# Another order of combines, attention results and norms in the tail of a two-layer transformer kernel

## The chip, the core and the metric

The kernel runs on one core of one Trainium2 chip. Its engines are TensorE (PE, matmuls; PEld are its weight loads), VectorE (DVE), ScalarE (ACT), GpSimd (POOL) and SyncE (SP, which only issues DMAs). Each works through its own queue of instructions in program order, and they wait for each other through semaphores. The metric is the time of one execution in device microseconds.

## The reference

Four sublayers follow each other on x of shape (4, 256, 128), each added to x:

```
x = x + xattn0(ctx, layernorm(x))     # 16 heads, keys from 512 context and 256 own rows
x = x + ffn0(layernorm(x))            # 32 experts, top 4 per token, capacity 160, and a shared one
x = x + xattn1(layernorm(x), ctx)     # one head: relu scores / sqrt(128) + mask, no softmax, relu of the result
x = x + ffn1(layernorm(x))            # 32 experts computed for all tokens, weights of the top 8 of sigmoid(logits)
```

The change lies between the end of ffn0 and the end of ffn1. There, ffn0's routed result is the sum over four experts for each token:

```
gathered = out_e[flat_e, minimum(pos, capacity - 1)]
contrib  = gathered * (flat_g * keep)[:, None]
routed   = zeros.at[tok].add(contrib)
```

The second attention and the second FFN are

```
scores = relu(einsum('bqe,bke->bqk', qp, kp));  logits = scores / sqrt(dk) + mask
out    = relu(einsum('bqk,bke->bqe', logits, vp))
aff    = sigmoid(x @ Wr + br);  top_v, top_i = top_k(aff, 8)        # weights of the experts
gate = silu(x @ Wg[e] + bg[e]);  up = x @ Wu[e] + bu[e];  down = (gate * up) @ Wd[e] + bd[e]
```

## The kernel before

The 1024 tokens lie in SBUF as 8 tiles of 128 (x_tok), two tiles for each of the four batches. All of the order around the change is written out by hand, engine by engine, and waits are on semaphores that count steps.

When the last of the 32 experts has been stored in HBM (slots_out), GpSimd issues 32 indirect DMAs, gather(t, k), four for each tile, in the loop at line 563; each brings one chosen expert's row of every token of the tile. Among these gathers stand ln_pow(k, b) calls: for norm k and batch b GpSimd waits for ln_stats[k], then computes rstd as (variance + eps) to the power -0.5 in two instructions (lines 497 and 498). Norm 1 is that ahead of the attention, norm 2 that ahead of the FFN.

VectorE's combine_tile(i) (line 1628) waits for a tile's four gathers and adds them to x_tok, weighted by gate, with four instructions. stats(k, b) (lines 1495 and 1498) are the mean and variance of a batch's two tiles, and layernorm(k, b) (line 1340) normalises them into h_tok. For batches 2 and 3 GpSimd has a layernorm of its own (line 554), and it also adds the attention mask for them: add_mask(b) (line 561), after ScalarE's relu_scores1(b).

A batch's attention goes: turn1 (transposes of h_tok, line 948), keep_hT, queries1 (line 919), keep_queries1, scores1 (line 929), relu_scores1 (line 1267), add_mask, weigh1 (line 939), attended1 (line 1647, VectorE: relu of the result, added to x_tok), then stats(2, b), ln_pow(2, b), layernorm(2, b), turn2 (line 954), keep_hT, route1 (line 962), logits (line 1654, adds the router's bias). For a half of the tokens (two batches) follow exp_logits (line 1273, ScalarE, with a load of its table ahead) and choose(h) (from line 1662, VectorE: the top 8 and the weights), then turn_weights (lines 972 and 978) on TensorE.

The second FFN is done for the two halves in turn, as 2 x 17 units v, the shared expert first (unit 0) and then 16 pairs of experts. In a unit TensorE runs up1(v) (two matmuls for the gate, line 995, and two upward ones, line 1000), down1(v - 1) (line 1008), what else the unit holds, and spread(v) (line 1020, the pair's weights spread over rows). ScalarE runs silu1(v) (line 1291), and VectorE gated(v): a first product (line 1700) that reads the upward matmul, and a second one (line 1706) that reads the spread. The upward matmul of unit v waits for the first product of unit v - 1, and down1(v) for the second product of unit v. Beside units of the early half stand the attention and routing steps of batches 2 and 3, in ladders of `if v == ...` that TensorE, ScalarE and VectorE each have. choose(0) runs ahead of gated(0), and so ahead of all of the units' VectorE work.

On GpSimd the order behind the gathers is ln_pow(1, 2), layernorm(1, 2), add_mask(2), ln_pow(1, 3), layernorm(1, 3), ln_pow(2, 2), layernorm(2, 2), add_mask(3), ln_pow(2, 3), layernorm(2, 3).

Of the kernel before, what the change touches and what calls it, by code (L numbers as in the profile page):

```python
# [15 lines left out]
def build(nc, A, out):  # L16
# [34 lines left out]
    with ctx:  # L51
# [353 lines left out]
        def _(pool):  # L405
# [157 lines left out]
            for i in range(XT * K0):  # L563
                gather(i // K0, i % K0)
                if i == 10:
                    ln_pow(1, 0)
                if i == 18:
                    ln_pow(1, 1)
                if i == 27:
                    ln_pow(2, 0)  # L570
                if i == 30:
                    ln_pow(2, 1)
            ln_pow(1, 2)
            layernorm(1, 2)
# [11 lines left out]
        def _(pe):  # L586
# [330 lines left out]
            def queries1(b):  # L917
                pe.wait_ge(ln_evac[1], b + 1)
                t.matmul(PS[:, 4, S:2 * S], w_kqv1[:, 0, :], hT[:, b * S:(b + 1) * S], start=True, stop=True) \
                    .then_inc(qp_filled, 1)  # L920
# [12 lines left out]
            def weigh1(b):  # L933
                pe.wait_ge(s2_masked, 2 * b + 2)
                if b > 1:
                    pe.wait_ge(logits_ready, b)
                for qt in range(QT):
                    for kt in range(CTB):
                        last = t.matmul(PS[:, B1_BANK[b], qt * D:(qt + 1) * D], lg[b % 2][:, kt, qt * P:(qt + 1) * P],
                                        vp[:, b * CTB + kt, :], start=(kt == 0), stop=(kt == CTB - 1))  # L940
                last.then_inc(o2_filled, 1)
# [94 lines left out]
            for v in range(2 * UNITS):  # L1036
                up1(v)
                if v:
                    down1(v - 1)
                if v == 0:  # L1040
                    turn_weights(0)
                if v == 2:
                    turn1(2)
                if v == 3:
                    queries1(2)
                if v == 4:
                    scores1(2)
                if v == 6:
                    weigh1(2)
                    turn1(3)  # L1050
                if v == 7:
                    queries1(3)
                if v == 8:
                    scores1(3)
                if v == 9:
                    turn2(2)
                if v == 10:
                    route1(2)
                if v == 11:
                    weigh1(3)  # L1060
                if v == 13:
                    turn2(3)
                if v == 14:
                    route1(3)
                if v == UNITS:
                    turn_weights(1)
                if v % UNITS == 1:
                    biases(v // UNITS)
                if v % UNITS:
                    spread(v)  # L1070
# [4 lines left out]
        def _(act):  # L1075
# [226 lines left out]
            for v in range(2 * UNITS):  # L1302
                silu1(v)
                if v == 0:
                    keep_weights(0)
                if v == 2:
                    keep_hT(1, 2, PS[:, 4, 0:S])
                if v == 3:
                    keep_queries1(2)
                if v == 4:  # L1310
                    relu_scores1(2)
                if v == 6:
                    keep_hT(1, 3, PS[:, 4, 0:S])
                if v == 7:
                    keep_queries1(3)
                if v == 8:
                    relu_scores1(3)
                if v == 9:
                    keep_hT(2, 2, PS[:, B1_BANK[2], S:2 * S])
                if v == 13:  # L1320
                    keep_hT(2, 3, PS[:, B1_BANK[3], S:2 * S])
                if v == 14:
                    exp_logits(1)
                if v == UNITS:
                    keep_weights(1)
# [3 lines left out]
        def _(dve):  # L1329
# [393 lines left out]
            add_mask(1)  # L1723
            attended1(0)
            stats(2, 0)
            layernorm(2, 0)
            attended1(1)
            stats(2, 1)
            combine_tile(4)
            layernorm(2, 1)  # L1730
            logits(0)
            logits(1)
            combine_tile(5)
            stats(1, 2)
            for _ in choose(0):
                pass

            chosen = choose(1)
            for v in range(2 * UNITS):
                gated(v)  # L1740
                if v == 1:
                    combine_tile(6)
                if v == 2:
                    combine_tile(7)
                    stats(1, 3)
                if v == 6:
                    attended1(2)
                    stats(2, 2)
                if v == 10:
                    logits(2)  # L1750
                if v == 11:
                    attended1(3)
                    stats(2, 3)
                if v == 14:
                    logits(3)
                if 15 <= v <= 17:
                    for _ in range(2 if v < 17 else 1):
                        next(chosen)
                if UNITS + 1 <= v <= UNITS + 4:
                    finish(0, v - UNITS - 1)  # L1760
# [19 lines left out]
```

## Time and profile before

| | us |
|---|---|
| median of 3 runs | 781.25 (780.23 to 783.11) |
| the profiled execution | 784.89 |
| its span on the core | 782.00 |
| TensorE busy | 670.8 (86%) |
| GpSimd from the first gather of ffn0's result | 604.67 |
| choose(0) starts | 657.00 |
| the first matmul of FFN unit 1 starts | 663.05 |

Times in the rows are microseconds from the start of the span. A row of the order of time has the start, the duration, the engine, the line of the kernel, the instruction and what it writes and reads by the program's names; neighbouring instructions of one kind are merged (x4), and the duration is then that of all of them. In brackets stands the idle time of the engine just before, and who ended it. Several buffers lie over older ones, so w_qkv, actT, oT or pT in a row can hold data of the FFN or the routing. PEclk is the clock granted to TensorE, 1.00 for 2.4 GHz and 0.50 for 1.2 GHz.

### The profile page before, as it was taken

What the parts mean: (1) busy time and instruction counts of PE and PEld (TensorE: products, weight loads), DVE (VectorE), ACT (ScalarE), POOL (GpSimd) and SP (SyncE); (2) the same over time, 40 slices, a digit from 0 to 9 for tenths busy, and PEclk for the clock granted to TensorE, in tenths of its full rate; (3) what the DMA queues carried; (4) which work ended last, traced back from release to release, by engine and by line L of the source; (5) the groups of instructions that cost most, each with busy time, mean ns of one, the idle gap of its engine ahead of it and who ended that gap; (6) DMA issues with size and microseconds to landing.
All of it is one profiled execution on the core that took longest, in us unless ns stands there. A gap on an engine that the chain in (4) does not pass through costs nothing.

```text
span 782.0 us, 13387 instructions
## 1 busy us (share of the span) xinstructions
PE 670.8 (86%) x4935; PEld 500.6 (64%) x4935; DVE 489.3 (63%) x859; ACT 353.4 (45%) x671; POOL 400.6 (51%) x402
## 2 busy tenths in 40 slices
PE   2668999999999999999998973949997164999997
PEld 1556777777777777777775851649997052676564
DVE  5737888888888888888887467002433235545554
ACT  1336776766767767668665121203332012333221
POOL 4457677686686776866864172760000774221000
PEclk9569999999999999999999985768999556999999
DMA  9800000000000000000000050125762620000000
GB/s 274 243 1 2 2 1 1 2 1 2 2 1 3 1 1 2 1 2 1 1 2 1 1 160 13 37 76 152 213 180 60 166 70 17 1 1 1 10 5 13
DMA packets 55770, 33.64 MB, mean 43 GB/s; under 512 B 13825, under 2 KB 54264, under 8 KB 55578
## 3 DMA queue, kind: packets, MB, share of 16 engines
q1 hardware_dynamic: 51722, 28.53, 13.0%
q0 software_dynamic: 2048, 3.28, 1.5%
q10 hardware_dynamic: 1936, 0.99, 0.5%
q8 instruction: 39, 0.64, 0.3%
q14 instruction: 25, 0.20, 0.1%
HBM read 25.83 MB, written 7.86 MB: 43 GB/s over the span
## 4 chain that ended last, share of the span: by engine, by line
PE 69%; POOL 9%; DVE 8%; issue 6%; DMA 4%; ACT 1%; SPq 1%; POOLq 0%; DVEq 0%; ACTq 0%
PE PS L633 14%; PE PS L735 11%; PE PS L720 10%; PE PS L995 4%; PE PS L1008 4%; PE PS L1000 4%; PE PS L670 4%; PE PS L713 3%; PE PS L889 3%; POOL slots_in L535 3%; PE PS L689 3%; PE PS L899 2%; POOL oT L544 2%; PE PS L804 2%; PE PS L739 2%
## 5 line engine op out<-in xcount | busy, mean ns | idle before, releaser
L1450 DVE TENSOR_REDUCE negm<-PS 128x1 bf16<-128x768 f32 x128 | 116.8, 955 | 26.8 <-PE PS L689 26.8
L633 PEld LDWEIGHTS PS<-w_qkv,actT 128*128 128x128 f32 x896 | 108.0, 196 | 23.9 <-issue 23.9
L633 PE MATMUL PS<-w_qkv,actT 128*128 128x128 f32 x896 | 120.1, 287 | 2.9 <-DVE actT L1403 2.9
L465 POOL TENSOR_TENSOR rk<-ssm,neg_half 128x8 f32<-128x8 f32 x64 | 106.5, 1664 | 5.3
L720 PE MATMUL PS<-kqT 64*128 64x256 f32 x768 | 99.3, 378 | 0.0
L735 PE MATMUL PS<-pT,v_cur 128*64 128x256 f32 x768 | 89.9, 383 | 0.6 <-issue 0.6
L1163 ACT ACTIVATE pT<-PS 128x512 f32<-128x512 f32 x64 | 34.7, 594 | 109.7 <-PE PS L720 109.7
L1161 ACT ACTIVATE pT<-PS,mask_bias 128x512 f32<-128x512 f32 x128 | 80.5, 679 | 8.0 <-PE PS L720 5.6
L468 POOL TENSOR_TENSOR kn<-kq_raw,rk 128x512 f32<-128x512 f32 x64 | 78.5, 1227 | 5.0
L720 PEld LDWEIGHTS PS<-kqT 64*128 64x128 f32 x768 | 74.3, 190 | 9.5
L544 POOL DMA_INDIRECT oT<-slots_out,dest_out x32 | 33.3, 1040 | 88.9 <-DMA slots_out<-actT 79.9
L735 PEld LDWEIGHTS PS<-pT,v_cur 128*64 128x64 f32 x768 | 52.6, 137 | 33.4 <-issue 10.6
L463 POOL TENSOR_SCALAR ssm<-ss 128x8 f32<-128x8 f32 x64 | 16.5, 258 | 95.5 <-DVE ss L1440 92.8
L1415 DVE CAST kqTb<-kqT 128x1024 bf16<-128x1024 f32 x32 | 39.6, 1236 | 38.8 <-ACT kqT L1148 38.8
L1458 DVE RECIPROCAL rcT<-PS 128x256 f32<-128x256 f32 x32 | 56.0, 1749 | 6.6 <-PE PS L739 6.6
L1291 ACT ACTIVATE w_qkv<-PS,vec 128x512 f32<-128x512 f32 (+1 forms) x34 | 23.4, 687 | 60.0 <-PE PS L995 59.9
L1440 DVE TENSOR_REDUCE ss<-kq_sq 128x8 f32<-128x512 f32 x64 | 43.5, 679 | 9.0 <-ACT kq_sq L1136 9.0
L1700 DVE SCALAR_TENSOR_TENSOR w_qkv<-PS,vec,w_qkv 128x512 f32<-128x512 f32 (+1 forms) x34 | 25.4, 747 | 33.6 <-PE PS L1000 27.0
L478 POOL TENSOR_TENSOR p_sum<-pT 128x512 f32<-128x512 f32 x32 | 41.1, 1286 | 9.1 <-ACT pT L1161 9.1
L481 POOL TENSOR_TENSOR p_sum<-p_sum,pT 128x512 f32<-128x512 f32 x32 | 40.6, 1270 | 5.5 <-ACT pT L1161 1.2
L1602 DVE TENSOR_TENSOR actT<-actT,PS 128x320 f32<-128x320 f32 x32 | 15.6, 486 | 44.2 <-ACT actT L1245 44.2
L535 POOL DMA_INDIRECT slots_in<-h_tok,dest_in x32 | 31.4, 982 | 22.3 <-DVE dest_in L1581 12.9
(241 smaller groups left out, 1254.5 us busy)
## 6 DMA issues: line engine op xcount, KB each, us to landing
slots_in<-zero_row SPq DMA_DIRECT2D x1, 2560.0 KB, 11.3
w_qkv<-slots_in SPq DMA_DIRECT2D x32, 80.0 KB, 2.2
slots_out<-actT SPq DMA_DIRECT2D x32, 80.0 KB, 2.0
w_g<-in_L_ffn_wg SPq DMA_DIRECT2D x16, 128.0 KB, 2.8
w_u<-in_L_ffn_wu SPq DMA_DIRECT2D x16, 128.0 KB, 2.9
oT<-in_L_ffn_wg SPq DMA_DIRECT2D x16, 128.0 KB, 2.5
oT<-in_L_ffn_wu SPq DMA_DIRECT2D x16, 128.0 KB, 2.5
pT<-in_L_ffn_wd SPq DMA_DIRECT2D x16, 128.0 KB, 2.8
```

The lines of the kernel that those rows point to most:

```text
L465: link(g.tensor_tensor(rk[:, 8 * j:8 * j + 8], ssm[:, 8 * j:8 * j + 8], neg_half[:, 0:8], ALU.pow))
L468: g.tensor_tensor(kn[:, 4 * j:4 * j + 4, :].rearrange("p t (h d) -> p t h d", h=2), kq_raw[:, 4 * j:4 * j + 4, :].rearrange("p t (h d) -> ...
L478: g.tensor_tensor(acc, pT[:, (6 * m + 0) % P_RING, :, :], pT[:, (6 * m + 1) % P_RING, :, :], ALU.add).then_inc(pool_added, 1)
L535: g.indirect_dma_start(out=slots_in[:, :], out_offset=bass.IndirectOffsetOnAxis(ap=dest_in[:, t, k:k + 1], axis=0), in_=h_tok[:, t, :], in ...
L544: g.indirect_dma_start(out=yg[:, t, k, :], out_offset=None, in_=slots_out[:, :], in_offset=bass.IndirectOffsetOnAxis(ap=dest_out[:, t, k:k ...
L633: last = t.matmul(PS[:, bank, i * P:(i + 1) * P], actT[:, m // HP, tile_i * P:(tile_i + 1) * P], w_qkv[:, a, cols], start=True, stop=True)
L720: last = t.matmul(PS[:, E_BANK + h, c * S:(c + 1) * S], kqT[m % 2][rows, col:col + P], kqT[m % 2][rows, NKEY:NKEY + S], start=False, stop= ...
L735: t.matmul(PS[h * DH:(h + 1) * DH, O_BANK, 0:S], v_cur[m % 2][:, c, h, :], pT[:, (6 * m + c) % P_RING, h, :], start=(c == 0), stop=(c == K ...
L1161: ins = s_.activation(pT[:, (6 * m + tile_i) % P_RING, :, :], src, ACT.Exp, bias=mask_bias[:, col:col + 1])
L1440: v_.tensor_reduce(ss[:, 8 * j:8 * j + 8], kq_sq[:, 4 * j:4 * j + 4, :].rearrange("p t (h d) -> p (t h) d", h=2), AX.X, ALU.add) \
L1450: v_.tensor_reduce(negm[:, i, h:h + 1], PS[:, M_BANK + 2 * h:M_BANK + 2 * h + 2, 0:NKEY // 2], AX.XY, ALU.max, negate=True).then_inc(m_rea ...
L1458: v_.reciprocal(rcT[:, :], PS[:, O_BANK, S:2 * S]).then_inc(rc_done, 1)
```

## The change

On VectorE, combine_tile(4) and combine_tile(5) with stats(1, 2) leave their places in the early half's chain. Tiles 4 to 7 are now combined behind gated(0) to gated(3), one in each unit, with stats(1, 2) in unit 1 and stats(1, 3) in unit 3 (was unit 2). attended1(1) and stats(2, 1) now stand ahead of layernorm(2, 0). On GpSimd, ln_pow(2, 0) and ln_pow(2, 1) both follow gather 26; gathers 27 to 31 follow them. On TensorE and ScalarE the steps of batch 2 move by one unit (turn1 to unit 3, queries1 to 4, scores1 to 5, weigh1 to 7), with attended1(2) and stats(2, 2) in unit 7; those of batch 3 keep their units. In unit 7 weigh1(2) stands ahead of queries1(3). Work and data are the same.

```diff
--- before.py
+++ after.py
@@ -566,9 +566,8 @@
                     ln_pow(1, 0)
                 if i == 18:
                     ln_pow(1, 1)
-                if i == 27:
+                if i == 26:
                     ln_pow(2, 0)
-                if i == 30:
                     ln_pow(2, 1)
             ln_pow(1, 2)
             layernorm(1, 2)
@@ -1039,16 +1038,16 @@
                     down1(v - 1)
                 if v == 0:
                     turn_weights(0)
-                if v == 2:
+                if v == 3:
                     turn1(2)
-                if v == 3:
+                if v == 4:
                     queries1(2)
-                if v == 4:
+                if v == 5:
                     scores1(2)
                 if v == 6:
-                    weigh1(2)
                     turn1(3)
                 if v == 7:
+                    weigh1(2)
                     queries1(3)
                 if v == 8:
                     scores1(3)
@@ -1303,11 +1302,11 @@
                 silu1(v)
                 if v == 0:
                     keep_weights(0)
-                if v == 2:
+                if v == 3:
                     keep_hT(1, 2, PS[:, 4, 0:S])
-                if v == 3:
+                if v == 4:
                     keep_queries1(2)
-                if v == 4:
+                if v == 5:
                     relu_scores1(2)
                 if v == 6:
                     keep_hT(1, 3, PS[:, 4, 0:S])
@@ -1723,27 +1722,23 @@
             add_mask(1)
             attended1(0)
             stats(2, 0)
-            layernorm(2, 0)
             attended1(1)
             stats(2, 1)
-            combine_tile(4)
+            layernorm(2, 0)
             layernorm(2, 1)
             logits(0)
             logits(1)
-            combine_tile(5)
-            stats(1, 2)
             for _ in choose(0):
                 pass
 
             chosen = choose(1)
             for v in range(2 * UNITS):
                 gated(v)
-                if v == 1:
-                    combine_tile(6)
-                if v == 2:
-                    combine_tile(7)
-                    stats(1, 3)
-                if v == 6:
+                if v <= 3:
+                    combine_tile(4 + v)
+                if v == 1 or v == 3:
+                    stats(1, 2 + v // 2)
+                if v == 7:
                     attended1(2)
                     stats(2, 2)
                 if v == 10:
```

## Rows read from the trace of the kernel before

**Rows 1.** The page: the span, and its first part, busy us and shares of each engine.

```profile
span 782.0 us, 13387 instructions
...
PE 670.8 (86%) x4935; PEld 500.6 (64%) x4935; DVE 489.3 (63%) x859; ACT 353.4 (45%) x671; POOL 400.6 (51%) x402
```

**Rows 2.** Order of time (start us, us, engine, line); first TensorE, then all engines.

```profile
640.30 4.93 PE L939 MATMUL PS<-vp,actT 128*128 128x128 f32 x32
...
643.48 0.42 DVE L1647 SCALAR_TENSOR_TENSOR x_tok<-PS,x_tok 128x256 f32<-128x256 f32 x1 [1.61 <-PE PS L939]
...
646.98 0.41 DVE L1647 SCALAR_TENSOR_TENSOR x_tok<-PS,x_tok 128x256 f32<-128x256 f32 x1
...
647.95 0.25 DVE L1498 BATCH_NORM_AGGREGATE mv<-st 128x2 f32<-128x6 f32 x2
...
650.82 0.72 POOL L498 TENSOR_TENSOR rstd<-ve,neg_half 128x2 f32<-128x2 f32 x1
651.65 0.60 DVE L1340 TENSOR_SCALAR h_tok<-x_tok,mv,rstd 128x128 f32<-128x128 f32 x2 [2.06 <-POOL rstd L498]
...
652.31 0.69 PE L954 MATMUL PS<-ident,h_tok 128*128 128x128 f32 x2 [3.59 <-DVE h_tok L1340]
```

**Rows 3.** The same view, the routing of the early half and choose(0).

```profile
648.12 0.60 PE L962 MATMUL PS<-w_r,hT 128*128 128x32 f32 x4 [0.56 <-ACT hT L1207]
...
653.43 1.28 ACT L1273 ACT_TABLE_LOAD   x1
...
654.63 0.23 DVE L1654 TENSOR_TENSOR pT<-PS,br_b 128x64 f32<-128x64 f32 x1 [2.25 <-PE PS L962]
654.78 1.50 DVE L1628 SCALAR_TENSOR_TENSOR x_tok<-oT,gate,x_tok 128x128 f32<-128x128 f32 x4
654.89 0.31 ACT L1273 ACTIVATE pT<-pT 128x128 f32<-128x128 f32 x1 [0.17 <-DVE pT L1654]
...
657.00 0.20 DVE L1662 TENSOR_SCALAR pT<-pT 128x128 f32<-128x128 f32 x1
```

**Rows 4.** The same view: statistics, GpSimd's norm, a combine and a unit's start.

```profile
656.84 0.25 DVE L1498 BATCH_NORM_AGGREGATE mv<-st 128x2 f32<-128x6 f32 x2
...
658.31 1.61 POOL L554 TENSOR_SCALAR h_tok<-x_tok,mv,rstd 128x128 f32<-128x128 f32 x2
...
669.79 1.51 DVE L1628 SCALAR_TENSOR_TENSOR x_tok<-oT,gate,x_tok 128x128 f32<-128x128 f32 x4
...
671.96 1.02 PE L995 MATMUL PS<-hT,w_g 128*128 128x512 f32 x2
```

**Rows 5.** The same view of TensorE alone, units 4 to 6.

```profile
677.83 1.89 PE L929 MATMUL PS<-actT,kpT 128*128 128x256 f32 x8
...
679.78 1.02 PE L995 MATMUL PS<-hT,w_g 128*128 128x512 f32 x2
...
681.50 1.05 PE L1008 MATMUL PS<-w_u,w_qkv 128*128 128x128 f32 x8
682.39 0.38 PE L1020 MATMUL PS<-v_cur,kq_sq 96*128 96x512 bf16 x1
682.61 1.02 PE L995 MATMUL PS<-hT,w_g 128*128 128x512 f32 x2
...
687.01 0.38 PE L948 MATMUL PS<-ident,h_tok 128*128 128x128 f32 x2
```

**Rows 6.** The same view of GpSimd alone: the mask's addition and the norm behind it.

```profile
679.58 2.50 POOL L561 TENSOR_TENSOR actT<-actT,ff0T 128x512 f32<-128x512 f32 x2 [19.66 <-ACT actT L1267]
...
683.18 1.59 POOL L554 TENSOR_SCALAR h_tok<-x_tok,mv,rstd 128x128 f32<-128x128 f32 x2
```

**Rows 7.** Busy us of each engine by stretch, with the granted clock (PEclk).

```profile
core 0: us, PE busy (x) PEld busy (x) DVE busy (x) ACT busy (x) POOL busy (x), PEclk, DMA share, GB/s
576.40:579.20 2.80, 1.54 (x15) 1.31 (x14) 0.09 (x1) 0.44 (x1) 0.00 (x0) 1.00 0.51 136
...
725.40:727.60 2.20, 0.62 (x4) 0.36 (x4) 2.03 (x7) 0.59 (x1) 0.00 (x0) 1.00 0.00 0
728.00:731.60 3.60, 3.60 (x7) 1.07 (x6) 0.06 (x1) 1.28 (x2) 0.00 (x0) 0.53 0.00 0
```

## The prediction

> **What bounds the kernel now.** I read the page first [rows 1]: 782.00 us of span, TensorE busy for 670.8 of them. The change touches only what follows the 32 experts of layer 0, so I went on to the order of time from 640 us. It falls into two stretches that are bound differently. Up to about 663 us it is a chain of small hand-overs: VectorE takes an attention result and its statistics, GpSimd the root, VectorE normalises, TensorE turns and routes, ScalarE takes the exponential, VectorE runs choose(0) [rows 2, 3]. TensorE mostly waits there. From 663 us, when unit 1 of layer 1's FFN starts, TensorE works nearly without a gap: units follow each other back to back, and a unit with nothing added takes 682.61 - 679.78 = 2.83 us [rows 5]. A microsecond saved ahead of unit 1 therefore shortens the kernel, and in the unit stretch only what makes TensorE wait costs anything.
>
> **The early half starts sooner.** I walk the chain. attended1(0) starts at 643.48 when weigh1(0) is done; the block of both weigh1 began at 640.30 and took 4.93 us, so weigh1(1) ends at 645.23 [rows 2]. Before, attended1(1) sat behind layernorm(2, 0) on VectorE, and ended its statistics at 647.95 + 0.25 = 648.20; GpSimd then still had gathers queued and took up the root only to end it at 650.82 + 0.72 = 651.54, and layernorm(2, 1) starts at 651.65 [rows 2].
> Changed: attended1(1) starts at about 645.30. From its start to the end of its statistics were 647.95 + 0.25 - 646.98 = 1.22 us [rows 2], so they end at 646.5. From the end of statistics to the end of the root it takes 1.1 us: stats(1, 2) end at 656.84 + 0.25 = 657.09, and GpSimd's norm, which starts 0.1 behind its root, starts at 658.31 [rows 4]. GpSimd is free for it, because ln_pow(2, 1) now stands ahead of gathers 27 to 31. Root at 647.65, layernorm(2, 1) at 647.7 instead of 651.65: 3.95 us sooner. Here the next thing is late: route1(0) starts at 648.12 and takes 0.60 [rows 3], and turn2(1) stands behind it, so it starts at 648.7 instead of 652.31: 3.6 sooner. From there the old distance to logits(1) is 654.63 - 652.31 = 2.32, at most 0.4 less if TensorE is still at its upper clock. More than that can't be had, as the table load for the exponential starts when ScalarE has kept hT, at 653.43, takes 1.28, and ended 0.18 before the exponential of 654.89 [rows 3]. So the exponential moves by 3.6 to 3.9; I take 3.85.
> Then choose(0): the exponential ended at 654.89 + 0.31 = 655.20, but choose(0) began at 657.00, since combine_tile(5) and stats(1, 2) stood in the way from 654.78 [rows 3]. These leave; with 0.07 for the hand-over the gain is 657.00 - 655.27 = 1.73. combine_tile(4) stood under the wait for the root and was free; it goes without a gain. Sum: choose(0), and with it unit 1 and all later units, start 3.85 + 1.73 = 5.58 us sooner, between 5.3 and 5.8.
> Gathers 27 to 31 now follow the roots: 27 from about 647.8, and at 1.3 us each the last is issued by 654.3 (before, the last stood behind the root of 650.82). Their first user is combine_tile(6), in unit 2, at about 668 in the changed kernel: some 10 us of cover. SP's queue is passed by nothing.
>
> **What the units pay.** I keep the old times for the units and subtract 5.58 at the end. combine_tile(4) in unit 0 lies in VectorE's idle time. In unit 1 combine_tile(5) with stats(1, 2) takes the place that combine_tile(6) had, from 669.79 [rows 4]. The pair took 656.84 + 0.25 - 654.78 = 2.31 before [rows 3, 4], so the statistics end at 672.10, and gated(2) starts at about 672.05 and ends its first product, 0.75 long, at 672.8. The upward matmul of unit 3 waits for that product: it would be due at 671.96 [rows 4] - 0.21 (turn1 has left unit 2) + 0.86 (half of the 1.72 of the two pairs) = 672.61, and starts near 673.0, with the weights loaded. That costs 0.4. The turn in unit 3 is then due at 673.0 + 0.86 + 0.89 (down1, 682.39 - 681.50 [rows 5]) = 674.75. Its norm comes from GpSimd: from the end of statistics to the end of the norm are 658.31 + 1.61 - 657.09 = 2.83 [rows 4], hence 674.93, seen at 675.0. Another 0.25. Together 0.65; bounds 0 (if the low clock lasts longer here, TensorE is later and hides both) and 1.2.
> In units 3 and 4 the combines delay gated(4) to 679.3, where the matmul that waits is due at 679.56: free, by 0.2.
> Now the item that the change of order brings. scores1(2) moves to unit 5 and weigh1(2) to unit 7, but turn1(3) stays in unit 6. turn1(3) needs layernorm(1, 3), and on GpSimd's queue this stands behind add_mask(2), which needs the scores. The chain from scores1(2) to that norm is read from before: 677.83 to 683.18 + 1.59 = 684.77, with 0.06 to hand over 7.0 us [rows 5, 6]; 2.5 of it is add_mask(2) itself [rows 6]. Before, TensorE had 687.01 - 677.83 = 9.18 us of own work in that time [rows 5], so the wait was covered by 2.2. Changed, between the start of scores1(2) and turn1(3) lie 1.95 for the scores and the spread (679.78 - 677.83), 1.72 for the two matmul pairs of unit 6 (681.50 - 679.78) and 0.89 for down1(5) (682.39 - 681.50): 4.56 [rows 5]. TensorE waits 7.0 - 4.56 = 2.44 us at turn1(3). Behind it stand spread(6), all of unit 7 with weigh1(2), and ScalarE's keep_hT; nothing of TensorE's can pass it. It isn't won back, since the later units were bound by TensorE's own work. Bounds 1.9 and 3.0.
> The moved matmuls themselves cost nothing: the same ones run in other units. turn2(2) in unit 9 keeps about 2 us of slack, since attended1(2) goes to unit 7, one unit later, and its norm had 5 us.
>
> **The clock.** In the second half TensorE was busy for only 0.62 of 2.20 us from 725.4 and ran at half clock (1.2 of 2.4 GHz) right after: granted clock 0.53 over 728.0 to 731.6, fully busy, so 3.6 x 0.47 = 1.69 us lost [rows 7]. A wait of 2.44 us with nothing in it is like that. Against it stands a short wait in the expert loop that lost no clock (granted 1.00 over 576.4 to 579.2, busy 1.54 of 2.80 us) [rows 7]. Bounds 0 and 3.4, twice the row; I take the row, 1.7.
> Sum: -5.58 + 0.65 + 2.44 + 1.69 = -0.80 us. The profiled execution took 784.89 (2.89 around the span), the median of the three runs is 781.25; I apply the difference to the median: 780.5.
> One rule speaks against the change. The Trainium skill, "SBUF — State Buffer", says of its single rule for the shared port pair that a VectorE operation with two SBUF inputs and a GpSimd operation that reads SBUF exclude each other for the whole instruction. combine_tile(6) would then run beside GpSimd's layernorm(1, 2), and by the page the turn in unit 3 would come up to 1.5 us later (the time of one combine), the sum +0.7. No row of before has these two side by side.
>
> **The rivals.** (a) The waits come as said, but TensorE keeps its clock at 1.0: -5.58 + 0.65 + 2.44 = -2.5, 778.8. For it: the wait is flanked by dense work, where 725.4 was preceded by half-empty units. (b) The wait at turn1(3) isn't there, because the norm comes in time: -5.58 + 0.65 = -4.9, 776.3. Against it: GpSimd's order is in the code, and each link has a row. (c) Slower: the clock falls at turn1(3) and stays at half. A microsecond there costs half a microsecond, and -2.5 is used up when it lasts over 5.0 us; with twice the row's loss, 3.4, the sum is +0.9, 782.2, and every further low stretch adds 1.7. For it: the wait's end and the work behind it may again be judged too thin. Against it: units 7 and 8 hold the most extra matmuls. (d) The change doesn't do what it says: attended1(1) doesn't get ahead and only the 1.73 of choose(0) is won, while the costs remain: -1.73 + 0.65 + 2.44 + 1.69 = +3.05, 784.3. Against it: weigh1(1)'s end lies 1.75 before the old attended1(1) at 646.98.
>
> **How the numbers follow.** Forecast 0.44, (a) 0.28, (b) 0.09, (c) 0.13, (d) 0.06. A wait at another place of the second half can also go or come with the clock, which puts about 1 us on each case. The range holds the forecast and (a) whole and most of (c): 777.2 to 783.2; left out are most of (b), (d), and the far end of (c). About 0.5% or 3.9 us is what a measurement of this kernel can tell from no change. Below 777.3 lie (b) and a little of (a): 0.13. Above 785.2 lie ends of (c) and (d): 0.04. Within: 0.83.
>
> **What would show it.** layernorm(2, 1) 3.9 us sooner and right after the root; choose(0) starting within 0.1 us of the exponential, near 651.4; the first matmul of unit 1 near 657.5; a wait of VectorE's product ahead of unit 3's upward matmul, 0.4; TensorE idle for 2.4 us ahead of turn1(3), near 681 to 683, released by GpSimd's norm; the granted clock in the microseconds after it. Wrong would be the sum if turn1(3) doesn't wait, if the exponential is held by something other than route1(1) and the table load, or if the clock falls at other places than before.

## The result, and the profile after

The changed kernel takes 777.73 us (median of 5 executions, 776.58 to 778.10) where the kernel before takes 781.25 (780.23 to 783.92): 3.5 us less by the medians. The ratio that is estimated from all executions is 0.994 (95% interval 0.992 to 0.9959), which is 4.7 us less (6.3 to 3.2). The forecast was 0.8 us less. The time lies within the range of 777.2 to 783.2, close to its lower end. The direction was right, the size short by 2.7 us or more.

Below is the page of the changed kernel: span, busy time of each engine, and TensorE's granted clock in 40 slices. Its span is 5.9 us shorter than before [rows 1], while the medians differ by 3.5: the pair of profiled executions overstates the gain.

```profile
span 776.1 us, 13386 instructions
...
PE 669.0 (86%) x4935; PEld 499.6 (64%) x4935; DVE 489.8 (63%) x859; ACT 353.5 (46%) x671; POOL 400.1 (52%) x402
...
PEclk9969999999999999999999985767999658999999
```

The chain of the early half, in order of time; it answers to [rows 2, 3].

```profile
641.66 0.42 DVE L1646 SCALAR_TENSOR_TENSOR x_tok<-PS,x_tok 128x256 f32<-128x256 f32 x1 [0.46 <-PE PS L938]
...
643.45 0.42 DVE L1646 SCALAR_TENSOR_TENSOR x_tok<-PS,x_tok 128x256 f32<-128x256 f32 x1 [0.56 <-PE PS L938]
...
645.07 0.71 POOL L498 TENSOR_TENSOR rstd<-ve,neg_half 128x2 f32<-128x2 f32 x1
...
645.82 0.66 DVE L1339 TENSOR_SCALAR h_tok<-x_tok,mv,rstd 128x128 f32<-128x128 f32 x2 [0.65 <-POOL rstd L498]
...
646.22 0.75 PE L961 MATMUL PS<-w_r,hT 128*128 128x32 f32 x4 [0.56 <-ACT hT L1206]
...
646.79 0.67 PE L953 MATMUL PS<-ident,h_tok 128*128 128x128 f32 x2
...
647.89 1.28 ACT L1272 ACT_TABLE_LOAD   x1
...
649.09 0.23 DVE L1653 TENSOR_TENSOR pT<-PS,br_b 128x64 f32<-128x64 f32 x1 [1.86 <-PE PS L961]
649.35 0.31 ACT L1272 ACTIVATE pT<-pT 128x128 f32<-128x128 f32 x1 [0.17 <-DVE pT L1653]
...
649.69 0.23 DVE L1661 TENSOR_SCALAR pT<-pT 128x128 f32<-128x128 f32 x1 [0.38 <-ACT pT L1272]
```

attended1(1) (643.45) now comes right after weigh1(1), its root (645.07) isn't behind gathers any more, layernorm(2, 1) starts at 645.82 instead of 651.65, turn2(1) (646.79) stands right behind route1(0) (646.22 + 0.75), and choose(0) (649.69) starts 0.03 us after the exponential ends (649.35 + 0.31). The order of the steps is as forecast; the times lie 1.7 to 1.9 us ahead of it (layernorm(2, 1) was forecast at 647.7, choose(0) near 651.4), because attended1(0) itself came 1.82 us sooner than before (641.66 against 643.48).

TensorE in the units, which answers to [rows 5]: the starts of units 1 and 2, unit 3's upward matmul and its turn1(2), the start of unit 4, scores1(2) in unit 5, turn1(3) in unit 6, and units 7 and 8.

```profile
655.55 1.08 PE L994 MATMUL PS<-hT,w_g 128*128 128x512 f32 x2
...
659.62 1.02 PE L994 MATMUL PS<-hT,w_g 128*128 128x512 f32 x2
...
663.50 1.12 PE L999 MATMUL PS<-hT,w_g 128*128 128x512 f32 x2
...
665.94 0.44 PE L947 MATMUL PS<-ident,h_tok 128*128 128x128 f32 x2 [0.42 <-POOL h_tok L554]
...
666.44 1.02 PE L994 MATMUL PS<-hT,w_g 128*128 128x512 f32 x2
...
672.31 1.89 PE L928 MATMUL PS<-actT,kpT 128*128 128x256 f32 x8
...
679.30 0.44 PE L947 MATMUL PS<-ident,h_tok 128*128 128x128 f32 x2 [2.27 <-POOL h_tok L554]
...
679.79 1.04 PE L994 MATMUL PS<-hT,w_g 128*128 128x512 f32 x2
680.65 1.89 PE L999 MATMUL PS<-hT,w_g 128*128 128x512 f32 x2
...
686.50 1.02 PE L994 MATMUL PS<-hT,w_g 128*128 128x512 f32 x2
```

GpSimd's part of it and one combine of VectorE; it answers to [rows 4, 6].

```profile
664.04 1.85 POOL L554 TENSOR_SCALAR h_tok<-x_tok,mv,rstd 128x128 f32<-128x128 f32 x2
674.05 2.50 POOL L561 TENSOR_TENSOR actT<-actT,ff0T 128x512 f32<-128x512 f32 x2 [8.17 <-ACT actT L1266]
...
676.84 0.72 POOL L498 TENSOR_TENSOR rstd<-ve,neg_half 128x2 f32<-128x2 f32 x1
677.66 1.58 POOL L554 TENSOR_SCALAR h_tok<-x_tok,mv,rstd 128x128 f32<-128x128 f32 x2
...
664.09 1.59 DVE L1627 SCALAR_TENSOR_TENSOR x_tok<-oT,gate,x_tok 128x128 f32<-128x128 f32 x4
```

The two waits that were forecast are there. TensorE idles at turn1(2) until 665.94 and at turn1(3) until 679.30, released both times by GpSimd's norm. The chain from scores1(2) (672.31) to turn1(3) (679.30) is 6.99 us, against 7.0 forecast; add_mask(2) (674.05, 2.50) and the norm of batch 3 (677.66) stand in it as in [rows 6].

The clock, by stretch (busy us of the engines, then the granted clock). Half clock follows the wait: 680.7 to 684.0 at 0.50, fully busy, 3.3 x 0.5 = 1.65 us. The last row is the place where the kernel before ran at 0.53 [rows 7]: here it is 1.00.

```profile
core 0: us, PE busy (x) PEld busy (x) DVE busy (x) ACT busy (x) POOL busy (x), PEclk, DMA share, GB/s
676.00:679.30 3.30, 1.03 (x10) 0.84 (x8) 0.75 (x1) 0.00 (x1) 3.06 (x5) 1.00 0.00 0
680.70:684.00 3.30, 3.30 (x11) 2.27 (x10) 0.80 (x2) 0.69 (x1) 0.00 (x0) 0.50 0.00 0
...
723.70:728.00 4.30, 4.30 (x26) 2.92 (x24) 0.75 (x1) 1.28 (x2) 0.00 (x0) 1.00 0.00 0
```

Stage by stage, from the starts of the named instructions in both profiles:

| stretch | before | after | difference | forecast |
|---|---|---|---|---|
| span's start to the first gather | 604.67 | 604.30 | -0.37 | 0 |
| first gather to choose(0) | 52.33 | 45.39 | -6.94 | -5.58 |
| choose(0) to unit 1 | 6.05 | 5.86 | -0.19 | 0 |
| unit 1 | 5.86 | 4.07 | -1.79 | 0 |
| units 2 and 3 | 6.32 | 6.82 | +0.50 (0.94 of waits, less 0.44 of queries1 that left) | +0.65 of waits |
| units 4 to 7 | 15.48 | 20.06 | +4.58 (2.49 wait, 1.65 clock, 0.44 of queries1) | +4.13 |
| units 8 to 17 | 37.22 | 37.23 | +0.01 | 0 |
| unit 18 | 5.72 | 4.08 | -1.64 | 0 |
| unit 19 to the span's end | 48.35 | 48.29 | -0.06 | 0 |

Every term that the forecast had is there within 0.3 us, but for the first. The rest of the 5.9 us is in three rows of which it had nothing, or too little: the stretch to choose(0), unit 1 and unit 18. In the last two the granted clock is higher than before (1.00 against 0.69 in unit 1, 1.00 against 0.53 in unit 18); that the first has to do with it too is a guess at this point. The experiments ask which of them belongs to the change and which to the execution.

### The profile page after: what moved, and what is told of

Read it like the earlier page. It is cut to its first block, busy times and chain, and to the rows that moved or that the text cites. A ratio compares the mean times of both kernels' runs of the same rounds, so it can differ in the third digit from the quotient of the medians.

```text
span 776.1 us, 13386 instructions
## 1 busy us (share of the span) xinstructions
PE 669.0 (86%) x4935; PEld 499.6 (64%) x4935; DVE 489.8 (63%) x859; ACT 353.5 (46%) x671; POOL 400.1 (52%) x402
## 4 chain that ended last, share of the span: by engine, by line
PE 71%; DVE 9%; POOL 8%; issue 5%; DMA 4%; ACT 2%; SPq 1%; POOLq 0%; DVEq 0%; ACTq 0%
PE PS L632 14%; PE PS L734 11%; PE PS L719 10%; PE PS L888 4%; PE PS L669 4%; PE PS L712 3%; PE PS L1007 3%; POOL slots_in L535 3%; PE PS L994 3%; PE PS L999 3%; PE PS L688 3%; PE PS L898 3%; PE PS L803 2%; PE PS L738 2%; POOL rk L465 1%
## 5 line engine op out<-in xcount | busy, mean ns | idle before, releaser
L1601 DVE TENSOR_TENSOR actT<-actT,PS 128x320 f32<-128x320 f32 x32 | 15.6, 487 | 45.2 <-ACT actT L1244 45.0
```

## The experiments

They stand in the order in which they ran. A measured difference is 782 us times the ratio less one, with the interval in brackets. "The theory of the waits" is the forecast's mechanism; "the theory of the clock" says that the missing gain is TensorE's clock, which is higher in unit 1 because TensorE's pause ahead of it is shorter. The rival to both is that a part of the difference was a slow execution of the kernel before. Totals are compared across experiments by their differences to the kernel before, which ran beside each of them.

**e1_norm_first.** On GpSimd, the norm of batch 3 ahead of the mask of batch 2:

```diff
             layernorm(1, 2)
-            add_mask(2)
             ln_pow(1, 3)
             layernorm(1, 3)
+            add_mask(2)
```

> The changed kernel, with ln_pow(1, 3) and layernorm(1, 3) ahead of add_mask(2) on GpSimd's queue. Theory: TensorE's 2.4 us wait at turn1(3) hangs on this order alone, and the low clock behind it (3.3 us at half, 1.65 lost) on the wait; both go, 4.1 us less than the changed kernel, about 773.6 us, and granted clock 1.00 from unit 1 to unit 16. Rival 1: the clock falls without the wait as well: only 2.4 less, 775.3. Rival 2: add_mask(2), now later, holds weigh1(2) in unit 7 instead: no gain, 777.7.

Measured: 776.63 us, -7.2 us against before (-9.7 to -4.8). TensorE in unit 6, and GpSimd:

```profile
678.53 1.05 PE L1007 MATMUL PS<-w_u,w_qkv 128*128 128x128 f32 x8
679.42 0.38 PE L947 MATMUL PS<-ident,h_tok 128*128 128x128 f32 x2
...
673.40 1.58 POOL L554 TENSOR_SCALAR h_tok<-x_tok,mv,rstd 128x128 f32<-128x128 f32 x2
676.61 2.49 POOL L561 TENSOR_TENSOR actT<-actT,ff0T 128x512 f32<-128x512 f32 x2 [1.63 <-ACT actT L1266]
```

turn1(3) (679.42) follows down1 with no idle time, its norm (673.40 + 1.58) is done 4.4 us before it is needed, and add_mask(2) (676.61) is in time for weigh1(2). The wait hung on the order of two steps on GpSimd. Both the wait and the low clock behind it are gone in this profile. The total can't tell the theory (773.6, 7.7 less than before) from rival 1 (775.3, 6.0 less): both lie in the interval.

**e2_early_alone.** The kernel before with the new order of the early half alone, on GpSimd and on VectorE:

```diff
-                if i == 27:
+                if i == 26:
                     ln_pow(2, 0)
-                if i == 30:
                     ln_pow(2, 1)
...
-            layernorm(2, 0)
             attended1(1)
             stats(2, 1)
+            layernorm(2, 0)
             combine_tile(4)
             layernorm(2, 1)
```

> The kernel before with the early half's new order alone (attended1(1) ahead of layernorm(2, 0), both ln_pow of norm 2 behind gather 26); combines and ladders as before. Theory of the waits: the exponential 3.3 to 3.8 us sooner (combine_tile(4) can hold layernorm(2, 1) by half a us), everything behind it as far, 777.6 us; the pause of TensorE ahead of unit 1 keeps its length, and the low clock lasts until 4 us into unit 1 as before. Rival: the clock's rise moves by chance of place, and the gain is anything between 1.5 and 5.5.

Measured: 779.55 us, -2.5 us (-3.9 to -1.2). From the first gather to choose(0) are 49.3 us, which is 3.0 less than in the profile before and less than the 3.3 to 3.8 expected: combine_tile(4) (646.94 + 1.51) ends 0.6 us after the root (647.85) and holds layernorm(2, 1) until 648.49. Unit 1 takes 5.87. The gain is that of the earlier exponential, and unit 1 is as slow as before.

**e3_late_alone.** The changed kernel with the old order of the early half:

```diff
-                if i == 26:
+                if i == 27:
                     ln_pow(2, 0)
+                if i == 30:
                     ln_pow(2, 1)
...
+            layernorm(2, 0)
             attended1(1)
             stats(2, 1)
-            layernorm(2, 0)
             layernorm(2, 1)
```

> The changed kernel with the early half's order as before: only the combines in the units and the moved ladders. Waits: choose(0) 1.7 us sooner, then 0.65 and 2.4 of waits and 1.7 of clock given back: 3.0 slower than before, 784.3 us. Theory of the clock: TensorE's pause ahead of unit 1 shrinks by 1.7 to 2 us, the clock rises sooner there and gives back 1.8 more: 1.2 slower than before, 782.5.

Measured: 784.82 us, +1.8 us (+0.3 to +3.3). choose(0) comes 1.7 us sooner (50.3 from the first gather), TensorE idles 2.26 us at turn1(3), the clock falls behind it, and unit 1 takes 4.96. By its sign this settles half of the question: the combines and ladders by themselves cost more than they bring. It doesn't tell the two theories apart, as the interval holds both 3.0 and 1.2.

**e4_ladders_alone.** The kernel before, with only the steps of batch 2 moved by a unit, on TensorE as below and on ScalarE and VectorE (attended1(2), stats(2, 2)) to match:

```diff
-                if v == 2:
+                if v == 3:
                     turn1(2)
-                if v == 3:
+                if v == 4:
                     queries1(2)
-                if v == 4:
+                if v == 5:
                     scores1(2)
                 if v == 6:
-                    weigh1(2)
                     turn1(3)
                 if v == 7:
+                    weigh1(2)
                     queries1(3)
```

> The kernel before with the steps of batch 2 moved by one unit (turn1, queries1, scores1, weigh1, attended1) and nothing else. Theory: a wait of 2.4 us at turn1(3), 1.7 more for the clock behind it: 785.3 us. Rival: the wait comes, the clock holds: 783.7. Rival: the wait is due to the combines, not to the ladder: 781.3.

Measured: 785.72 us, +2.9 us (+1.7 to +4.1). The wait stands in the row of turn1(3), with all combines where they were:

```profile
688.49 0.44 PE L948 MATMUL PS<-ident,h_tok 128*128 128x128 f32 x2 [2.26 <-POOL h_tok L554]
```

So the wait belongs to the ladders and not to the combines. In this profile the clock stayed at 1.00 behind it: unit 7 took 5.04 us, where it took 6.71 in the changed kernel.

**e5_changed_again.** The changed kernel itself, for a second draw.

> The changed kernel itself, beside the kernel before and the next three on one chip: its gain with more executions, and a second draw of where the clock falls. Theory of the waits alone (the clock the same as before on average but for the wait at turn1(3)): 1.4 less than before. With the clock's earlier rise in unit 1 as well: 2.6 to 3.5 less. By the first comparison: 3.5 less by the medians, 4.7 by the ratio.

Measured: 778.21 us, -2.9 us (-4.1 to -1.6; the medians differ by 3.9). The interval leaves out the 1.4 of the waits alone, by a little, and holds the 2.6 to 3.5 with the clock's gain in unit 1. The same wait, and no low clock behind it, by the stretches of the wait and of what follows (columns as above), and ahead of them the stretches before and in unit 1, which starts at 655.49:

```profile
652.50:655.50 3.00, 0.90 (x9) 0.63 (x9) 2.73 (x12) 0.59 (x1) 0.00 (x0) 1.00 0.07 22
656.00:659.00 3.00, 3.00 (x5) 0.95 (x4) 1.22 (x5) 0.97 (x2) 0.00 (x0) 0.50 0.00 0
...
677.60:680.90 3.30, 1.04 (x10) 0.85 (x8) 0.75 (x1) 0.00 (x0) 3.02 (x5) 1.00 0.00 0
680.90:684.50 3.60, 3.60 (x20) 2.60 (x21) 1.44 (x2) 1.07 (x2) 0.00 (x0) 1.00 0.00 0
```

Unit 1 took 5.72 us here, not 4.07, and not because the clock came up later: it was at 1.00 from 652.5 on, in TensorE's pause, and fell back to 0.50 as unit 1 began. In the changed kernel's first profile it was at 1.00 from 653.5 on and stayed there. The same program draws differently at each of these places.

**e6_weigh_in_unit6.** A smaller dose of the wait: weigh1(2) back in unit 6.

```diff
                 if v == 6:
+                    weigh1(2)
                     turn1(3)
                 if v == 7:
-                    weigh1(2)
                     queries1(3)
```

> The changed kernel with weigh1(2) back in unit 6, ahead of turn1(3). Theory: the wait at turn1(3) is GpSimd's chain (6.9 us) less TensorE's own work since scores1(2); with 1.8 us more of work in between it shrinks from 2.3 idle to about 0.6, and the clock holds behind it: 1.8 to 3.4 less than the changed kernel. Rival: add_mask(2) isn't done for weigh1(2), the wait moves there and keeps its length: no gain.

Measured: 776.70 us, -4.8 us (-6.3 to -3.2), 1.9 less than e5_changed_again beside it, though the intervals overlap. In the trace 1.8 us of work in the wait leave 0.48 idle, and the clock holds:

```profile
678.62 1.95 PE L938 MATMUL PS<-vp,actT 128*128 128x128 f32 x16
681.05 0.44 PE L947 MATMUL PS<-ident,h_tok 128*128 128x128 f32 x2 [0.48 <-POOL h_tok L554]
```

**e7_pause_filled.** The kernel before with matmuls that nobody reads in the pause ahead of turn_weights(0):

```diff
                 if v == 0:
+                    fill((512, 384))        # columns, into PSUM bank 2
                     turn_weights(0)
```

> The kernel before with 896 columns of matmuls that nobody reads in TensorE's idle 3 us between unit 0 and turn_weights(0), 3.0 us at the low clock. Theory of the clock: TensorE's idle time there is what keeps the clock low into unit 1, and filling it makes unit 1 take 4.1 instead of 5.9 us: 1.2 to 1.8 less than before. Rival: the clock in unit 1 has nothing to do with the pause: no change, or up to 0.3 slower where the filler runs over.

Measured: 779.95 us, -2.3 us (-3.2 to -1.3). In TensorE's order of time stand the filler, the two parts of turn_weights(0), and the starts of units 1 and 2:

```profile
656.96 1.77 PE L1025 MATMUL PS<-hT,w_kqv 128*128 128x512 f32 x4
659.98 0.62 PE L972 MATMUL PS<-ident,w_tok 128*33 128x128 f32 x4 [1.25 <-DVE w_tok L1683]
661.42 0.42 PE L978 MATMUL PS<-ident_b,v_cur 128*96 128x128 bf16 x4 [0.81 <-DVE v_cur L1692]
661.68 1.08 PE L995 MATMUL PS<-hT,w_g 128*128 128x512 f32 x2
...
665.75 1.02 PE L995 MATMUL PS<-hT,w_g 128*128 128x512 f32 x2
```

Unit 1 takes 4.07 us, against 5.86 before. The filler took 1.77 us and not the 3.0 expected, as the clock came up when it began (granted 0.99 over 656.9 to 658.8), and the pause isn't gone but 1.25 us long instead of 2.96. Work that produces nothing shortens the kernel by 2.3 us. The price of the pause was in the kernel before all along: not the 3 us of idle time, which other engines set, but the clock in the unit behind it.

**e8_wait_filled.** The changed kernel with 1280 such columns in the wait ahead of turn1(3):

```diff
                 if v == 6:
+                    fill((512, 512, 256))
                     turn1(3)
```

> The changed kernel with 1280 columns of matmuls that nobody reads ahead of turn1(3), 2.15 us at the full clock: the wait stays, TensorE just isn't idle in it. It tells the wait's price from the clock's. Theory: the clock never falls behind it; 1.1 less than the changed kernel on average (two draws of three fell, 1.65 each). Rival: the clock isn't governed by the idle time: no change.

Measured: 778.29 us, -3.4 us (-4.8 to -2.1); e5_changed_again beside it 778.21. The filler (677.58) ends as the turn (680.00) may start:

```profile
677.58 2.31 PE L1024 MATMUL PS<-hT,w_kqv 128*128 128x512 f32 x6
680.00 0.44 PE L947 MATMUL PS<-ident,h_tok 128*128 128x128 f32 x2
```

The expected 1.1 us isn't to be seen. The clock stayed up in this profile, as it did without the filler in e5_changed_again, so this run can't tell. What the low clock behind this wait costs on average stays open between 0 and about 1.6 us.

**e9_combine_between.** As e1_norm_first, with combine_tile(5) between the two products of unit 1, where VectorE idled 1.52 us waiting for the spread:

```diff
                 if u:
                     ins.then_inc(f_gated, 1)
+                    if between is not None:         # 5 in unit 1
+                        combine_tile(between)
                     dve.wait_ge(f_gated, n_gated(v))
```

> The changed kernel with the norm of batch 3 ahead of the mask of batch 2 (as e1_norm_first) and combine_tile(5) between the two products of unit 1, where VectorE idles 1.5 us. Theory: the waits at unit 3's upward matmul and at turn1(2), together 0.95 us, come from combine_tile(5) and stats(1, 2) standing behind unit 1's second product; they go, units 2 and 3 take 2.83 and 3.04 us, and the kernel is 0.95 below e1_norm_first: 6.9 less than before. Rival: the second product of unit 1 comes late and down1(1) with it: as e1_norm_first, 6.0 less.

Measured: 775.15 us, -7.7 us (-9.9 to -5.6). The starts of units 2, 3 and 4, and VectorE's combine ahead of its second product:

```profile
659.29 1.02 PE L994 MATMUL PS<-hT,w_g 128*128 128x512 f32 x2
...
662.12 1.02 PE L994 MATMUL PS<-hT,w_g 128*128 128x512 f32 x2
...
665.16 1.02 PE L994 MATMUL PS<-hT,w_g 128*128 128x512 f32 x2
...
657.96 1.50 DVE L1627 SCALAR_TENSOR_TENSOR x_tok<-oT,gate,x_tok 128x128 f32<-128x128 f32 x4
659.59 0.69 DVE L1707 TENSOR_TENSOR w_qkv<-w_qkv,PS 128x512 f32<-128x512 f32 x1
```

Units 2 and 3 take 2.83 and 3.04 us, with no wait. Both expected numbers are met in the trace; the total is only 0.5 less than e1_norm_first's, and the intervals are too wide to show the 0.95 us.

**e10_pauses_filled.** The same, with 256 unread columns ahead of turn_weights(0) and 640 between the two parts of turn_weights(1):

```diff
                 if v == 0:
+                    fill((256,))
                     turn_weights(0)
...
                 last.then_inc(wT_filled, 1)
+                if h == 1:
+                    fill((512, 128))
                 pe.wait_ge(split_ready, h + 1)
```

> The same, with 256 columns of unread matmuls in the pause ahead of turn_weights(0) and 640 between the two parts of turn_weights(1). Theory of the clock: unit 1 takes 4.1 to 4.6 us instead of 5.2 on average, and the clock no longer falls in the second half, where it fell in 2 of 10 profiles: 0.7 to 1.3 less than e9, 7.9 less than before. Rival: the fillers change nothing: as e9.

Measured: 773.73 us, -9.1 us (-10.9 to -7.3). Unit 1 takes 4.07, unit 18 as well; but e9's profile had 4.07 and 4.08 without the fillers, and the intervals of the two overlap. What these fillers bring isn't shown.

**e11_warm_attention.** The same, with unread matmuls while TensorE waits for the first gathers, and both ln_pow of norm 2 behind gather 24:

```diff
+            pe.wait_ge(gathered[0], 16 * K0)
+            fill((512,) * 7)
             turn1(0)
             queries1(0)
             scores1(0)
+            fill((512,) * 3)
+            pe.wait_ge(gathered[3], 16 * K0)
+            fill((512,) * 3)
```

> The same again, with unread matmuls in TensorE's idle time ahead of turn1(0) (3584 columns from tile 0's gathers on) and on both sides of tile 3's gathers (1536 each), and both ln_pow of norm 2 behind gather 24. Theory: from the first gather to attended1(1) the chain waits for TensorE at half clock, and this is where executions of one kernel differ; warm, scores1 takes 1.9 instead of 3.8 us, attended1(1) comes about 3 us sooner: 11 less than before. Rival: GpSimd's gathers bind that stretch, and TensorE's clock there is free: as e10. Rival: a filler runs over its idle time at the low clock and holds a turn: slower than e10.

Measured: 772.55 us, -10.2 us (-12.2 to -8.2), the fastest version: 1.3% below the kernel before (ratio 0.987, 0.9844 to 0.9895). The attention stretch from 620 to 650 us, first of e10 and then of e11:

```profile
620.00:650.00 30.00, 17.49 (x66) 12.70 (x66) 11.02 (x35) 5.23 (x11) 22.46 (x25) 0.61 0.30 74
```

```profile
620.00:650.00 30.00, 22.40 (x83) 14.80 (x84) 12.51 (x38) 7.77 (x14) 22.07 (x25) 0.83 0.29 72
```

The clock is 0.83 instead of 0.61, and attended1(0) comes 36.8 us after the first gather instead of 38.8. That is less than the 3 us expected. And e10's was a late draw: in e8_wait_filled, with nothing filled here, attended1(0) came after 36.9 us at a clock of 0.61 in the same stretch. Nor were the fillers enough to hold the clock, which was back at 0.50 from 636.5 to 639.5. Against e10 the intervals overlap, so a gain of this last step isn't shown, and with two edits in it none could be put down to the fillers alone.

**e12_before_again.** The kernel before, once more.

> The kernel before, unchanged, profiled once more. Theory: the trace on which the forecast rests was a slow draw, 784.9 us against medians of 781.3 to 782.6, because the clock fell once more in the second half (1.7 us, in 2 of 13 profiles) and stayed low for part of weigh1; this one ends near 782, its unit 18 follows unit 17's start by 4.1 us or so instead of 5.7, its unit 1 still takes 5.7 to 6.1, and from the first gather to choose(0) it takes 51.7 to 52.3 us. Rival: both traits belong to the kernel before: 784 to 785, and 5.7 again.

Measured: one execution of 782.88 us. Unit 18 (728.49) and unit 19 (732.56), which answer to the slow stretch of [rows 7]:

```profile
728.49 1.08 PE L995 MATMUL PS<-hT,w_g 128*128 128x512 f32 x2
...
732.56 1.02 PE L995 MATMUL PS<-hT,w_g 128*128 128x512 f32 x2
```

Unit 18 takes 4.07 us, not 5.72. Unit 1 takes 6.25, and from the first gather to choose(0) are 52.0. So the low clock in unit 18 doesn't come with every execution of the kernel before (of the other profiles only e7's had it); the slow unit 1 was there both times.

The draws side by side (us; a dash where the wait isn't in the kernel or is filled):

| kernel | first gather to choose(0) | unit 1 | idle at turn1(3), unit 7's clock | unit 18 |
|---|---|---|---|---|
| before | 52.3 | 5.86 | - | 5.72 |
| e12_before_again | 52.0 | 6.25 | - | 4.07 |
| e4_ladders_alone | 51.7 | 6.14 | 2.26, held | 4.08 |
| e7_pause_filled | 52.0 | 4.07 | - | 5.72 |
| e2_early_alone | 49.3 | 5.87 | - | 4.07 |
| e3_late_alone | 50.3 | 4.96 | 2.26, fell | 4.07 |
| changed | 45.4 | 4.07 | 2.27, fell | 4.08 |
| e5_changed_again | 45.6 | 5.72 | 2.26, held | 4.08 |
| e8_wait_filled | 45.2 | 5.71 | - | 4.08 |
| e1_norm_first | 46.6 | 5.20 | none | 4.08 |
| e6_weigh_in_unit6 | 46.1 | 5.51 | 0.48, held | 4.07 |
| e9_combine_between | 45.4 | 4.07 | none | 4.08 |
| e10_pauses_filled | 46.4 | 4.07 | none | 4.07 |
| e11_warm_attention | 44.4 | 4.07 | none | 4.08 |

## Why the prediction was right or wrong

**The step that failed.** The mechanism was right: every step that the forecast moved moved, and both waits came. Three terms of the sum -5.58 + 0.65 + 2.44 + 1.69 = -0.80 were mis-sized or left out. Unit 1 was moved as a block, at a cost of nothing, where it takes 1.0 us less on average (1.8 in the profiled pair). The clock behind turn1(3) was taken at 1.69, where it falls in two profiles of four, 0.8 on average. The early half was put at 5.58, where it is 6.2 on average. With these and the waits as measured the sum is -2.95. The paragraphs below take the terms one by one.

**The early half's start.** Forecast 5.58 us. The means of the table are 52.0 for the old order (four rows) and 45.8 for the new one (seven rows, without e11): 6.2. The step is right and 0.6 short. In the old order the roots were queued behind gathers, so the time to choose(0) hardly varies (51.7 to 52.3), though attended1(0) comes anywhere from 37.0 to 38.8 us after the first gather. In e12_before_again it came at 642.50, and attended1(1) waited until 647.14 all the same. The new order follows weigh1 itself, and profits when the clock comes up early: TensorE reached 1.00 at 643 us in the profile before and at 640 in that of the changed kernel, where attended1(0) came after 37.4 us. The forecast took weigh1's end from one execution in which it was late; in e1, where it is late as well (39.0), the new order needs 46.6, 5.7 less than the profile before.

**The waits in units 2 and 3.** Forecast 0.65, measured 0.94. Of the missing 0.29 some 0.24 are GpSimd's: its norm of 1.61 us [rows 4] takes 1.85 beside combine_tile(6), which takes 1.59 instead of 1.51. The forecast named this contention, by a rule of the Trainium skill, "SBUF — State Buffer" (the single rule for the shared port pair), that such a pair exclude each other for a whole instruction, and gave it up to 1.5 us. The trace shows both done within 1.85 us, with 0.24 and 0.08 us of delay, where one after the other they would need 3.1. The measurement decides: they disturb each other, but don't take turns by whole instructions.

**The wait at turn1(3).** Forecast 2.44, measured 2.48: in the four kernels that have it unfilled, unit 6 takes 5.52 or 5.53 us, and in e1 3.05. (The bracket of the row says 2.26, as it counts from the modelled end of the matmul before.) Right in place, size and cause: e4 shows that the ladder brings it, e1 that GpSimd's order makes it, e6 that it shrinks by the work put in.

**The clock behind it.** Forecast 1.69, measured 1.65 where it fell; but it fell in two profiles of four. As an average the term should have been about 0.8, with four profiles to say so. Its row was unit 18's, which itself was slow in two of twelve profiles. The forecast treated as certain what its own row against (the short wait of [rows 7] that lost no clock) showed to be a matter of the case. Rival (a) of the prediction, the clock holding, is the other half.

**The term that was missing.** Unit 1 takes 6.03 us on average where TensorE pauses 2.9 us or more ahead of turn_weights(0) (before, e2, e4, e12), and 5.03 where it pauses less (the seven kernels with combines in the units and no filler there). The change takes the 1.7 us of combine_tile(5) and stats(1, 2) out of that pause; TensorE's work in unit 0 stands in it as before. The forecast moved unit 1 as a block. It should have asked what happens to a stretch at low clock when the idle time in front of it changes. e7 shows the price of the pause by cutting it from 2.96 to 1.25 us and changing nothing else: 2.3 us. That the change's shorter pause is what brings its 1.0 us is not shown to the same degree. No run changes the pause by moving the two steps alone, and pauses of 1.2 to 1.6 us drew anything from 4.07 to 5.72. The traces bear it out where the clock was low up to unit 1: with the long pause it rose 3.5 us into the unit (before, e2), with the short one after 1.8 and 2.3 us (e3, e1). In e5, e6 and e8 it had risen in unit 0 or the pause and fell again as unit 1 began. In e4 and e12 it rose in unit 0 and fell in the long pause itself.

**The base.** The sum was made against one profiled execution 3.6 us above the median. e12_before_again, without the slow unit 18, shows that 1.65 of it was that execution's. The forecast applied its difference to the median, so the level did no harm; but the late end of weigh1 and the row for the clock both came from that execution. It also makes the profiled pair differ by 5.9, where the two comparisons give 4.7 and 2.9.

With the averages, the changed kernel's sum is -6.2 (choose(0)) - 1.0 (unit 1) + 0.95 (units 2 and 3) + 2.5 (turn1(3)) + 0.8 (the clock) = -2.95 us. Measured: -4.7 (-6.3 to -3.2) in the first comparison, -2.9 (-4.1 to -1.6) in the second. The same terms give the others:

| kernel | sum of its terms | measured |
|---|---|---|
| e1_norm_first | -6.25 | -7.2 (-9.7 to -4.8) |
| e2_early_alone | -2.7 | -2.5 (-3.9 to -1.2) |
| e3_late_alone | +1.55 | +1.8 (+0.3 to +3.3) |
| e4_ladders_alone | +3.3 | +2.9 (+1.7 to +4.1) |
| e6_weigh_in_unit6 | -5.55 | -4.8 (-6.3 to -3.2) |
| e7_pause_filled | -1.95 | -2.3 (-3.2 to -1.3) |
| e9_combine_between | -7.2 | -7.7 (-9.9 to -5.6) |

All lie within their intervals. The terms were read from profiles of the same kernels, so this shows that nothing large is left over, not that each term is exact. Open stay the first comparison's extra 1.8 us, whose interval just leaves the sum out while the second holds it, and the average price of the clock behind turn1(3).

## What to carry to other kernels

When a step is moved to another place of a hand-written order, follow it through the queues of all engines: here a score step went one unit later on TensorE, and a norm that nobody had touched came 2.4 us late, as it stood behind that step's mask on GpSimd; swapping the two there made it 7.2 us less than before instead of 2.9 to 4.7. Price a low clock by how often it comes, not by the one profile at hand, and ask for every stretch right behind a pause what the pause costs it: putting unread matmuls into 3 us of idle TensorE brought 2.3 us, while at the other places where it was tried no gain is shown. Take one more profile of the base before a difference of half a per cent is explained.

## What the runs showed of the hardware

Whether TensorE's clock falls behind a pause of a given length isn't fixed. The same 2.26 us of idle time in dense work was followed by half clock (1.2 of 2.4 GHz) in two profiles and by full clock in two; the same sparse stretch ahead of unit 18 in two of twelve. Unit 1 of one and the same kernel took 4.07 us in one execution and 5.72 in another: both times the clock had risen before the unit began (granted 1.00 from 653.5 and from 652.5 us on), and in the second it fell to 0.50 from 656 to 659 us, behind a pause of 1.34 us against 1.19. GpSimd's tensor_scalar from SBUF and VectorE's scalar_tensor_tensor with two SBUF inputs, side by side, slowed each other: 1.85 instead of 1.61 us for the one and 1.59 instead of 1.51 us for the other.
